# Expert stage in tiles of 128 rows: raw weights in a two-slot ring, eight split pieces per tile, two of them made by GpSimd

**Trace summary.** One profiled execution on the slowest core, in us unless ns is written; L12 is line 12 of the kernel. 1 busy time (PEld: TensorE's weight loads), 2 busy tenths in 40 slices (PEclk: granted clock), 3 DMA queues, 4 the chain that ended last, 5 costly groups with the idle time before them and its releaser, 6 DMA issues.

```text
span 1219.1 us, 21200 instructions
## 1 busy us (share of the span) xinstructions
PE 1098.1 (90%) x6788; PEld 903.1 (74%) x6788; DVE 854.9 (70%) x2004; ACT 579.8 (48%) x1292; POOL 261.5 (21%) x219
## 2 busy tenths in 40 slices
PE   2598999986999989999999929999999999999993
PEld 2466666654666668878888718999998998998993
DVE  3545555536999976667776548888887888888881
ACT  1233444425666634444444415564564565556550
POOL 1150000003666630222222220111111111111111
PEclk9899999997999999999999958999999999999997
DMA  7543322318993000110011457778868868778754
GB/s 188 141 165 101 97 97 97 97 49 238 381 382 112 0 12 1 28 28 27 27 27 51 121 156 255 239 227 244 250 209 249 261 196 261 235 222 252 237 141 125
DMA packets 124079, 189.77 MB, mean 156 GB/s; under 512 B 35032, under 2 KB 36284, under 8 KB 123976
## 3 DMA queue, kind: packets, MB, share of 16 engines
q1 hardware_dynamic: 113544, 170.09, 42.4%
q0 software_dynamic: 10496, 19.18, 8.4%
HBM read 137.02 MB, written 55.49 MB: 158 GB/s over the span
## 4 chain that ended last, share of the span: by engine, by line
PE 66%; DVE 12%; SPq 5%; ACT 5%; DMA 5%; issue 5%; POOL 1%; DVEq 1%; ACTq 0%; POOLq 0%
PE bank L1002 7%; PE bank L1195 6%; PE bank L1196 6%; PE bank L1197 6%; PE bank L1211 6%; PE bank L1213 6%; PE bank L1212 6%; PE bank L1087 4%; DMA ctx<-in_ctx_dram 4%; DVE Wel L1397 3%; PE bank L1161 2%; PE bank L1055 2%; PE bank L1064 2%; PE bank L1103 2%; ACT att L834 2%
## 5 line engine op out<-in xcount | busy, mean ns | idle before, releaser
L1195 PE MATMUL bank<-mTh,w1l 128*128 128x256 f32 x640 | 182.2, 285 | 4.7 <-DVE w1l L1596 4.7
L1196 PE MATMUL bank<-mTl,w1h 128*128 128x256 f32 x640 | 182.2, 285 | 0.0
L1197 PE MATMUL bank<-mTh,w1h 128*128 128x256 f32 x640 | 182.1, 285 | 0.0
L708 POOL DMA_INDIRECT total<-y_t,row_i x40 | 65.8, 1644 | 420.5 <-DVE y_t L1623 407.8
L681 POOL TENSOR_TENSOR We<-We,W_hc 128x512 f32<-128x512 f32 x64 | 100.1, 1594 | 241.6 <-ACT We L794 241.6
L904 ACT ACTIVATE w2h<-raw 128x512 fp32r<-128x512 f32 x160 | 99.4, 621 | 109.8 <-PE bank L1213 108.1
L1195 PEld LDWEIGHTS bank<-mTh,w1l 128*128 128x128 f32 x640 | 123.9, 194 | 5.8 <-issue 5.1
L1211 PE MATMUL bank<-w2h,h1l 128*128 128x512 f32 x320 | 126.4, 395 | 0.0
L1213 PE MATMUL bank<-w2h,h1h 128*128 128x512 f32 x320 | 124.7, 390 | 0.0
L1212 PE MATMUL bank<-w2l,h1h 128*128 128x512 f32 x320 | 124.5, 389 | 0.0
L1196 PEld LDWEIGHTS bank<-mTl,w1h 128*128 128x128 f32 x640 | 123.9, 194 | 0.7
(11 more groups left out here) (206 smaller groups left out, 2359.7 us busy)
## 6 DMA issues: line engine op xcount, KB each, us to landing
raw<-in_L_ffn_w_dram SPq DMA_DIRECT2D x40, 1024.0 KB, 8.0
raw<-in_L_ffn_w_dram SPq DMA_DIRECT2D x20, 2048.0 KB, 9.1
lists<-zeros SPq DMA_DIRECT2D x12, 2560.0 KB, 21.3
ctx<-in_ctx_dram SPq DMA_DIRECT2D x16, 768.0 KB
xs<-lists SPq DMA_DIRECT2D x20, 512.0 KB, 8.0
ctx<-in_ctx_dram SPq DMA_DIRECT2D x16, 512.0 KB
b_t<-in_L_ffn_b_dram SPq DMA_DIRECT2D x20, 256.0 KB, 8.3
x_all<-in_x_dram SPq DMA_DIRECT2D x4, 800.0 KB
```

What stands on the lines that cost most here:

```text
L1195: nc.tensor.matmul(bank[f % 2][:, 0:TR], wl, mTh[p][:, c, :], start=(c == 0), stop=False)
L1196: nc.tensor.matmul(bank[f % 2][:, 0:TR], wh, mTl[p][:, c, :], start=False, stop=False)
L1197: m = nc.tensor.matmul(bank[f % 2][:, 0:TR], wh, mTh[p][:, c, :], start=False, stop=(c == KC - 1))
```

**Timings so far.**

| what | value |
|---|---|
| median of 3 runs | 1220.74 us (1219.41 to 1221.25) |
| the profiled execution's own time | 1220.83 us, span 1219.1 us |
| busy: PE, DVE, ACT, POOL | 90%, 70%, 48%, 21% |
| expert stage, first matmul to last | 732.66 to 1194.9 us of the span |
| 800 to 1100 us: PE busy, granted clock | 100%, 1.00 |
| 800 to 1100 us: DVE, ACT, POOL busy | 83%, 57%, 14% |
| DMA share of 800 to 1100 us | 0.77 to 0.80 |

**Computes.**

```python
probs = softmax(mla_out @ router_w + router_b)        # (16, 100, 8)
topw, topi = top_k(probs, 2);  topw = topw / (topw.sum(-1) + 1e-8)
combine = sum(one_hot(topi, 8) * topw[..., None], axis=-2)
h1 = einsum('bsd,edf->ebsf', mla_out, w1) + b1        # w1: (8, 512, 1024)
h1 = gelu(h1, approximate=False)
h2 = einsum('ebsf,efd->ebsd', h1, w2) + b2            # w2: (8, 1024, 512)
out = hs + 0.3 * einsum('bse,ebsd->bsd', combine, h2) # gated and added to x
```

**Modification.** Tiles become 128 rows, so 32 of them in place of 20, in straight code in place of a loop. In both products the rows are now the stationary operand and 512 weight columns move; the hidden rows come out with rows on the partitions, get their bias from VectorE and their GELU from ScalarE, and are transposed by TensorE (8 transposes of 128x128 more per tile). The raw weights of two experts lie in a ring and each expert is loaded once, the first two during the attention. A tile's weights are split in 8 pieces of 128x1024: ScalarE and VectorE make six (high and low part), GpSimd makes both parts of pieces 3 and 7, piece 3 three tiles ahead. Splits are still made once per tile. ScalarE issues the row loads and weighs the result. TensorE's order interleaves the next tile's first product with this tile's transposes and second product. The 8 scattered loads of `b1` at the start go away. The core of the diff:

```diff
-TR = 256
-TW = TR // P
+TR = P
 NT = (TOP * B * S + E * (TR - 1)) // TR
 NTE = -(-B * S // TR)
-W1_ORDER = (*range(0, FC, 2), *range(1, FC, 2))
+HALF = FF // 2
+UNITS = 2 * KC + FC
+PIECES = UNITS // 2
+POOL_PIECES = (3, 7)
+XS = 4
+ITEMS = 6
...
+def raw_units(k):
+
+    first = 4 * (k % 2) + k // 2 if k < KC else 2 * k
+    return first, first + (3 if k < KC else 2), 2 if k < KC else 1
...
+                def load_raw(e, part):
+                    if part == 0:
+                        sp.dma_start(raw[:, e % 2, 0:2 * KC, :].rearrange("p (c h) n -> p c (h n)", c=KC),
+                                     w1[e].rearrange("(c p) n -> p c n", p=P)).then_inc(raw_loaded[0], 16)
+                    else:
+                        sp.dma_start(raw[:, e % 2, 2 * KC:UNITS, :], w2[e].rearrange("(f p) n -> p f n", p=P))                             .then_inc(raw_loaded[1], 16)
+
+                def reload_raw(e, part, lows, pool_lows):
+                    sp.wait_ge(low_done, lows)
+                    sp.wait_ge(pool_low, pool_lows)
+                    load_raw(e, part)
+                    sp.wait_ge(raw_loaded[part], (e + 1) * 16)
+                    sp.sem_inc(raw_ready[part], 1)
...
+                for e in range(2):
+                    for part in range(2):
+                        load_raw(e, part)
...
+                for e in range(2, E):
+                    freed = [expert_value(1 + i, e - 2, PIECES * (NT + 2)) for i in range(4)]
+                    before_outputs, outputs = outputs, expert_value(0, e - 2, NT)
+                    reload_raw(e, 0, freed[0], freed[1])
+                    if e > 2:
+                        reload_biases(e - 1, before_outputs)
+                    reload_raw(e, 1, freed[2], freed[3])
+                reload_biases(E - 1, outputs)
...
+            def split(t, k, slot):
+                if t > 0:
+                    pool.wait_ge(used, USED_NTH[t - 1, k])
+                pool.tensor_copy(part_of(w1h, w2h, k), raw_of(slot, k)).then_inc(pool_high, 1)
+                pool.wait_ge(pool_high, POOL_NTH[t, k])
+                pool.tensor_tensor(part_of(w1l, w2l, k), raw_of(slot, k), part_of(w1h, w2h, k).bitcast(F32),
+                                   ALU.subtract).then_inc(pool_low, 1)
...
             for t in range(NT):
...
+                if t + 1 < NT:
+                    pool.wait_ge(raw_ready[1], need)
+                    split(t + 1, POOL_PIECES[1], slot_of(need))
+                pool.wait_ge(row_ready, t + 1)
+                pool.wait_ge(y_weighted, t + 1)
+
+                if t > 0:
+                    pool.wait_ge(added, t * 16)
+                pool.indirect_dma_start(total[:, :], bass.IndirectOffsetOnAxis(ap=row_i[t % 2][:, :], axis=0),
+                                        y_t[t % 2][:, :], None, compute_op=ALU.add).then_inc(added, 16)
+                need = following
+                if t + 3 < NT:
+                    following = need_of(pool, t + 3)
+                    pool.wait_ge(raw_ready[0], following)
+                    split(t + 3, POOL_PIECES[0], slot_of(following))
...
+            def split_high(t, k, slot):
+                if t > 0:
+                    act.wait_ge(used, USED_NTH[t - 1, k])
+                act.activation(part_of(w1h, w2h, k), raw_of(slot, k), ACT.Copy).then_inc(high_done, 1)
...
+            for t in range(NT):
+                if t > 0:
+                    split_high(t, 6, slot_of(before_need))
+                    weigh(t - 1)
+                if t + 3 < NT:
+                    load_rows(t + 3)
+                for h in range(2):
+                    high_hidden(t, h)
+                if t + 2 < NT:
+                    high_rows(t + 2)
+                    following = need_of(act, t + 2)
+                if t + 1 < NT:
+                    gelu(t + 1, 0)
+                if t + 2 < NT:
+                    act.wait_ge(raw_ready[0], following)
+                    split_high(t + 2, 0, slot_of(following))
+                    split_high(t + 2, 1, slot_of(following))
+                if t + 1 < NT:
+                    gelu(t + 1, 1)
+                if t + 2 < NT:
+                    split_high(t + 2, 2, slot_of(following))
+                if t + 1 < NT:
+                    act.wait_ge(raw_ready[1], need)
+                    split_high(t + 1, 4, slot_of(need))
+                    split_high(t + 1, 5, slot_of(need))
+                before_need, need = need, following
+            weigh(NT - 1)
...
+            def hidden(t, h):
+
+                if h == 0:
+                    pe.wait_ge(xTh_done, t + 1)
+                    pe.wait_ge(xTl_done, t + 1)
+                if t > 0:
+                    pe.wait_ge(biased, 2 * t - 1 + h)
+                for c in range(KC):
+                    if c % 2 == 0:
+                        piece_ready(t, 2 * h + c // 2)
+                    wh, wl = (w[:, c, h * HALF:(h + 1) * HALF] for w in (w1h, w1l))
+                    nc.tensor.matmul(bank[h][:, :], xTl[t % 2][:, c, :], wh, start=(c == 0), stop=False)
+                    nc.tensor.matmul(bank[h][:, :], xTh[t % 2][:, c, :], wl, start=False, stop=False)
+                    m = nc.tensor.matmul(bank[h][:, :], xTh[t % 2][:, c, :], wh, start=False, stop=(c == KC - 1))
+                    if c % 2 == 1:
+                        m.then_inc(used, 1)
...
+            def result(t):
+                if t >= 2:
+                    pe.wait_ge(y_sb, t - 1)
+                for f in range(FC):
+                    if f % 4 == 0:
+                        pe.wait_ge(h1Th_done, 2 * t + f // 4 + 1)
+                        pe.wait_ge(h1Tl_done, 2 * t + f // 4 + 1)
+                    if f % 2 == 0:
+                        piece_ready(t, KC + f // 2)
+                    wh, wl = w2h[:, f, :], w2l[:, f, :]
+                    nc.tensor.matmul(bank[4 + t % 2][:, :], h1Tl[:, f, :], wh, start=(f == 0), stop=False)
+                    nc.tensor.matmul(bank[4 + t % 2][:, :], h1Th[:, f, :], wl, start=False, stop=False)
+                    m = nc.tensor.matmul(bank[4 + t % 2][:, :], h1Th[:, f, :], wh, start=False, stop=(f == FC - 1))
+                    if f % 2 == 1:
+                        m.then_inc(used, 1)
...
+            rows_of(1)
+            for h in range(2):
+                hidden(0, h)
+            for t in range(NT):
+                if t + 1 < NT:
+                    hidden(t + 1, 0)
+                hidden_transposes(t)
+                if t + 2 < NT:
+                    rows_of(t + 2)
+                if t + 1 < NT:
+                    hidden(t + 1, 1)
+                result(t)
...
+            def split_low(t, k, slot):
+                dve.wait_ge(high_done, HIGH_NTH[t, k])
+                dve.tensor_tensor(part_of(w1l, w2l, k), raw_of(slot, k), part_of(w1h, w2h, k).bitcast(F32),
+                                  ALU.subtract).then_inc(low_done, 1)
...
+            def low_hidden(t, h):
+                dve.wait_ge(h1Th_done, 2 * t + h + 1)
+                dve.tensor_tensor(h1Tl[:, 4 * h:4 * h + 4, :], bank[2 + h][:, :].rearrange("p (f n) -> p f n", f=4),
+                                  h1Th[:, 4 * h:4 * h + 4, :].bitcast(F32), ALU.subtract).then_inc(h1Tl_done, 1)
...
+            before_slot, slot, next_slot = 0, 0, slot_of(need)
+            for t in range(NT):
+                if t > 0:
+                    output(t - 1, before_slot)
+                    split_low(t, 4, slot)
+                    split_low(t, 5, slot)
+                if t + 1 < NT:
+                    dve.wait_ge(biases_ready, need)
+                    add_bias(t + 1, 0, next_slot)
+                for h in range(2):
+                    low_hidden(t, h)
+                if t + 2 < NT:
+                    low_rows(t + 2)
+                    need = need_of(dve, t + 2)
+                if t > 0:
+                    split_low(t, 6, slot)
+                if t + 1 < NT:
+                    add_bias(t + 1, 1, next_slot)
+                before_slot, slot, next_slot = slot, next_slot, slot_of(need)
+                if t + 2 < NT:
+                    for k in (0, 1, 2):
+                        split_low(t + 2, k, next_slot)
+            output(NT - 1, before_slot)
```

More of the change, by code:

```diff
@@ L87, in over_batches, with nth, high_order, low_order @@
     step(B - 1, 1)
[L90 to L98, removed]
+def raw_units(k):
+    first = 4 * (k % 2) + k // 2 if k < KC else 2 * k
+    return first, first + (3 if k < KC else 2), 2 if k < KC else 1
+def nth(order):
+    return {k: i + 1 for i, k in enumerate(order)}
+def high_order():
+    order = [(0, k) for k in (0, 1, 2, 4, 5, 6)] + [(1, k) for k in (0, 1, 2)]
+    for t in range(NT):
+        order += [(t, 6)] if t > 0 else []
+        order += [k for k in ((t + 2, 0), (t + 2, 1), (t + 2, 2), (t + 1, 4), (t + 1, 5)) if k[0] < NT]
+    return order
+def low_order():
+    order = [(0, k) for k in (0, 1, 2, 4, 5, 6)] + [(1, k) for k in (0, 1, 2)]
+    for t in range(NT):
```

(254 more changed lines are left out.)

201 lines of the change are left out of this document (55 added, 146 removed).

**Predicted.** TensorE was taken to bound the expert stage at 12.35 us per tile; with waits, 12.7 us, so 406 us for 32 tiles in place of 466, a gain of 60. Predicted: 1160 us, between 1140 and 1195.

**Effect.** The edit cost 5.8% of the run time.

The kernel became slower: 1290.74 us (1289.63 to 1292.56) against 1220.51 us, a ratio of 1.0578, 95% interval 1.0559 to 1.0596. The profiled execution took 1289.72 us, its span is 1288.1 us.

What follows compares the result with a forecast made beforehand.

Steps and rivals of the forecast that it cites:

- TensorE's tile of 12.35 us: Expert stage: 48 matmuls of 0.23 us and 12 transposes of 0.109 us per 128-row tile; 32 tiles take 395 us.
- fewer padded rows: Expert stage: 4096 padded rows in place of 5120, less the added transposes, were to take 71 us less on TensorE.
- The length of each operation: Per-tile sums in the expert stage: VectorE about 11.8 us, ScalarE 11.2 plus two DMA issues, GpSimd 9 to 11.
- the second sum: GpSimd's two pieces per tile with the slower subtraction of 1594 ns, put at 4.5 us each in place of 3.8.
- about 11.8 is likelier: VectorE's work per tile: bounded at 12.7 us by doubled lengths, put lower for some overlap and an undoubled fixed part.
- the stated way to the other side: GpSimd's work slows VectorE's subtractions: 22% on 11.8 us and waits make 14.8 us per tile, kernel 1229 us; slower: 0.11.
- The saved weight traffic was hidden already and gives nothing by itself: Weight loads in the expert stage: loading less was to bring no gain by itself, as the traffic was already hidden.
- The start: Start of the expert stage: earlier weights save some 3 us, which filling the deeper pipeline takes back.

**Why the prediction was wrong.**

**The main cause.** The change was forecast at 1160 us and took 1290.74, 5.8% slower than before. The two weight pieces per tile that GpSimd splits hold up VectorE. While GpSimd copies or subtracts from SBUF, a VectorE operation with both operands in SBUF doesn't run, and the other way round. VectorE's low pieces (a weight piece of 1024 columns less its rounded copy) take 1.21 us alone and 1.74 us on average in the changed kernel, up to 3.43; an operation on one element per partition takes 2.32 us in place of 0.15. VectorE is then busy nearly without a break and sets the tile of 128 rows, 15.2 us in the median. With GpSimd's splits left out (its two pieces keep the first expert's values) and everything else kept, an undisturbed tile takes 12.5 us and the kernel 1221.07 us, 0.998 of the time before: 6.0% or 73 us less than the change, more than the whole slowdown. With GpSimd filling a buffer for about as long, 71 of 100 us, without reading, the kernel took 1219.71 us in one run.

**TensorE's tile of 12.35 us: right.** It was summed from 48 matmuls of 0.23 us and 12 transposes of 0.109. Where VectorE is not held up, tiles follow each other every 12.5 us, against 23.3 us for 256 rows before: 32 of them would take 400 us, an estimate, where 20 took 466. So fewer padded rows are worth nearly what was forecast, where nothing else holds a tile up.

**The length of each operation: near enough, alone.** The forecast of 11.8 us of VectorE work per tile leaves 1.2 us for each low piece, and unhindered they are 1.21 us. GpSimd's piece, copy and subtraction, was put at 3.8 to 4.5 us (the second sum gives 4.4). It takes 1.03 + 2.33 = 3.4 us at best and 1.29 + 2.80 = 4.1 us on average beside VectorE.

**The step that failed: "about 11.8 is likelier", VectorE's queue as a sum of lengths measured alone.** VectorE's own work was even less, 10.9 us per tile with GpSimd's splits left out (87.4 us busy in 100, tiles of 12.5). What the sum lacked is 4.1 us per tile of waiting for GpSimd, 132 us over 32 tiles; the two make 15.0 us. With over 90% of the tile planned on VectorE and over 70% of it on GpSimd, nearly every tile has the two side by side. The hold-up was the stated way to the other side, at a chance of 0.11 and with 22% for its size, taken from how GpSimd's own subtraction had stretched beside VectorE in another stage (1305 to 1594 ns). That had the right mechanism and the wrong use: the stretch fell on VectorE's low pieces at 43% (1.74 for 1.21 us), and it should have been the likeliest case, since every low piece has two SBUF operands and GpSimd's pieces are read from SBUF. That its 14.8 us per tile comes near the measured 15.2 is luck: it added too little hold-up to too much work. The mean of 1594 ns also hid the size. In the kernel before, these subtractions took from 1.26 us to 3.02, and the longest ran beside three VectorE subtractions with both operands in SBUF (start us, us, engine):

```profile
431.47 3.02 POOL L681 TENSOR_TENSOR We<-We,W_hc 128x512 f32<-128x512 f32 x1
```

```profile
431.46 1.88 DVE L1397 TENSOR_TENSOR Wel<-We,Weh 128x512 fp32r<-128x512 f32 x3
```

**A term that was left out: the ring at a change of expert.** "The saved weight traffic was hidden already and gives nothing by itself" priced what went away, not what the ring (the two slots that hold the raw weights and biases of two experts) adds. The biases of the next expert wait in the queue behind the raw weights of the one after it, and VectorE stood 47.8 us for them in five places. With the biases moved ahead the kernel took 1261.37 us, some 31 us less. With that and without GpSimd's splits it took 1191.91 us in one run (1224.16 for the kernel before beside it); about 28 us more are lost at three changes between short experts. How those 28 us divide between late biases and late weights wasn't tried and stays open. The 102 us that the two edits are worth together and these 28 make 130 of the 131 us between forecast and result.

**The start: no gain to be seen.** Weights that are there early were to save 3 us, and filling the deeper pipeline was to take them back. The first matmul starts at 733.19 us, before it was 732.66. It waits for the low part of the rows, which stands behind six low weight pieces in VectorE's queue, and the first three of these take 8.64 us beside GpSimd's first splits. With the biases moved it was 728.28 us, with the same work before it, so 3 us more or less can't be told apart here.

**What to carry to other kernels.**

Elementwise work given to GpSimd is not free help for VectorE: where VectorE's operation had two operands in SBUF and GpSimd's read SBUF, the two took turns here. So budget these two kinds of work as one queue. VectorE's six low pieces and its one-element operation are 6 x 1.21 + 0.15 = 7.4 us of a tile, GpSimd's two pieces 2 x (1.03 + 2.33) = 6.7 us: 14.1 us together, an estimate from their lengths alone, and already more than TensorE's 12.35. VectorE operations with an operand in PSUM ran at full speed beside the same GpSimd work, and so did VectorE beside GpSimd's fills. In a ring that loads each weight set once, issue the small companions (biases) ahead of the large transfers: that was worth 31 us here. Ask whether the shortest run of tiles, not the mean, covers a refill; here, with the biases moved and GpSimd's splits left out, three tiles at changes between short experts still lasted 22 us instead of 12.5.

**What the runs showed of the hardware that was not expected.**

The hold-up is for whole instructions and in both directions: whichever started first ran on. GpSimd's subtraction of 1024 columns takes 2.33 us at best and 3.50 at most, its copy 1.03 and 2.04, a VectorE subtraction between 1.21 and 3.43; each excess (1.17, 1.01 and 2.22 us) is less than one instruction of the other engine.

TensorE's clock made a long stall dearer. After the wait of 15.18 us the granted clock is 0.50, the lower of the two levels (1.2 GHz), and the matmuls of 512 columns start 0.43 us apart, where they start 0.23 us apart in an undisturbed stretch; ten such starts lose some 2 us, an estimate. In the 20 us from 700 on, with TensorE busy for 7.1 of them, the granted clock is 0.50, and the first matmuls of the stage are 0.43 us apart too. With undisturbed tiles, from 900 to 1000 us in the run without GpSimd's splits, it is 1.00.
